# Eight instead of six embedding fields looked up by one-hot matmuls, 32x32 turns on VectorE instead of TensorE transposes, and one-hot columns made partly by ScalarE

**Profiler page.** The page is one execution under the profiler, slowest core; times in us unless marked ns, Lnnn a source line. Parts: engine busy times, 40 slices in busy tenths (PEclk is TensorE's granted clock), DMA queues, the critical chain, the costliest instruction groups (busy, mean ns, idle before and its releaser), DMA issues.

```text
span 414.6 us, 5558 instructions
## 1 busy us (share of the span) xinstructions
PE 370.2 (89%) x2120; PEld 306.5 (74%) x2120; DVE 247.9 (60%) x251; ACT 110.2 (27%) x269; POOL 307.0 (74%) x330
## 2 busy tenths in 40 slices
PE   2894899999999999999999999999999999982662
PEld 1313788888788887888878988789888888862652
DVE  4003656577566787588857888667887678704000
ACT  0632123223132332233322333222333223301011
POOL 6777777777777777777777777777777777777771
PEclk9999999999599998899978999779999799985555
DMA  6039953329633368523696235872433323233231
GB/s 150 7 77 342 372 181 28 28 26 286 211 45 30 24 145 267 130 27 28 125 254 162 28 27 126 237 181 25 28 29 25 27 27 27 28 25 27 26 26 12
DMA packets 35004, 40.16 MB, mean 97 GB/s; under 512 B 10067, under 2 KB 29073, under 8 KB 34211
## 3 DMA queue, kind: packets, MB, share of 16 engines
q0 software_dynamic: 10240, 10.51, 25.8%
q1 hardware_dynamic: 20323, 29.04, 20.6%
q10 hardware_dynamic: 4416, 0.27, 0.6%
HBM read 39.71 MB, written 0.08 MB: 96 GB/s over the span
## 4 chain that ended last, share of the span: by engine, by line
PE 73%; DMA 9%; POOL 8%; issue 4%; ACTq 3%; DVE 1%; ACT 1%; POOLq 0%; DVEq 0%
PE looked_ps L592 36%; PE shared_ps L576 15%; PE tableT_ps L562 8%; POOL emb L288 8%; PE hidden_ps L629 6%; PE shared_ps L621 5%; DMA emb<-in_L_rec_tables,row_index 4%; DMA digits_dram<-digit_rows 3%; DMA digit_bc<-digits_dram 2%; ACTq L308 1%; PE hidden_ps L548 1%; DVE onehot L439 1%; DVE key L426 1%; ACT digit_rows L318 0%; PE tableT_ps L675 0%
## 5 line engine op out<-in xcount | busy, mean ns | idle before, releaser
L288 POOL DMA_INDIRECT emb<-in_L_rec_tables,row_index x320 | 305.3, 954 | 99.0 <-issue 91.7
L592 PE MATMUL looked_ps<-onehot,parts 128*128 128x512 f32 (+1 forms) x624 | 194.0, 437 | 0.0
L439 DVE TENSOR_TENSOR onehot<-key,group_id_ps 128x2048 fp32r<-128x2048 bf16 x78 | 178.1, 2283 | 16.6 <-PE looked_ps L592 16.1
L592 PEld LDWEIGHTS looked_ps<-onehot,parts 128*128 128x128 f32 (+1 forms) x624 | 114.4, 203 | 17.9 <-issue 0.9
L576 PEld LDWEIGHTS shared_ps<-tw_pair,tableT 128*128 128x128 f32 x600 | 81.7, 202 | 23.0 <-issue 14.5
L576 PE MATMUL shared_ps<-tw_pair,tableT 128*128 128x32 f32 x600 | 79.8, 278 | 10.6 <-DVE parts L446 7.3
L339 ACT ACTIVATE tableT<-tableT_ps 128x512 f32<-128x512 f32 x78 | 46.6, 597 | 107.2 <-PE tableT_ps L562 107.2
L446 DVE TENSOR_TENSOR parts<-shared_ps,parts 128x128 fp32r<-128x128 f32 x78 | 22.7, 291 | 68.5 <-ACT parts L347 68.5
L347 ACT ACTIVATE parts<-shared_ps 128x128 fp32r<-128x128 f32 x78 | 21.6, 277 | 114.4 <-PE shared_ps L576 114.4
L562 PEld LDWEIGHTS tableT_ps<-identity,table 128*128 128x128 f32 x300 | 39.9, 152 | 15.9 <-issue 7.2
L562 PE MATMUL tableT_ps<-identity,table 128*128 128x128 f32 x300 | 49.7, 290 | 0.0
(11 more groups left out here) (68 smaller groups left out, 104.0 us busy)
## 6 DMA issues: line engine op xcount, KB each, us to landing
table<-in_L_rec_tables SPq DMA_DIRECT2D x5, 3072.0 KB
digit_bc<-digits_dram SPq DMA_DIRECT2D x6, 1536.0 KB
emb<-in_L_rec_tables,row_index POOLq DMA_INDIRECT x320, 3.4
table<-in_L_rec_tables SPq DMA_DIRECT2D x1, 2048.0 KB
table<-in_L_rec_tables SPq DMA_DIRECT2D x1, 1024.0 KB, 6.1
table<-in_L_rec_tables SPq DMA_DIRECT2D x6, 53.0 KB
sparse_sb<-in_r_sparse_x SPq DMA_DIRECT2D x1, 208.0 KB, 2.6
tw_all<-in_L_rec_tw ACTq DMA_DIRECT2D x1, 128.0 KB, 22.4
```

The lines of the kernel that those rows point to most:

```text
L288: pool.indirect_dma_start(out=emb[:, n % RING, e * D:(e + 1) * D], out_offset=None, in_=rows_v, in_offset=bass.IndirectOffsetOnAxis(ap=row ...
L439: dve.tensor_tensor(onehot[:, j % SLOTS, :], key[:, s % 2, :], group_id_ps[:, g:g + 1].to_broadcast([P, B]), ALU.is_equal)\
L592: last = pe.matmul(looked_ps[q][:, :], parts[0:rows, j % SLOTS, part, :], onehot[0:rows, j % SLOTS, q * BANK:(q + 1) * BANK], start=g == 0 ...
```

**Starting point.**

- time, median of 3 runs: 415.67 us (415.21 to 416.88)
- span of the profiled execution (its time lies outside this page): 414.6 us
- PE (TensorE matmul) busy: 370.2 us, 89% of the span
- POOL (GpSimd) busy: 307.0 us, 74%
- DVE (VectorE) busy: 247.9 us, 60%
- ACT (ScalarE) busy: 110.2 us, 27%
- mean granted TensorE clock: 0.897

**Computes.**

```python
B, F, D, DENSE, CARD = (2048, 26, 64, 13, 12500)
H_BOT, H_TOP = (8, 16)
dense_out = jnp.maximum(dense_x @ w1 + b1, 0.0) @ w2 + b2
emb = jax.vmap(lambda t, idx: t[idx], in_axes=(0, 1), out_axes=1)(tables, sparse_x)
interaction = jnp.concatenate([emb.reshape(emb.shape[0], -1), dense_out], axis=1)
logits = jnp.maximum(interaction @ tw1 + tb1, 0.0) @ tw2 + tb2
return jax.nn.sigmoid(logits)
```

**Change tried.** The number of fields looked up goes from 6 to 8 (104 steps), that of gathered fields from 20 to 18 (288 indirect DMAs). Gathers go field by field instead of tile by tile, into a ring of 4 whole fields, and the last field has a semaphore for each quarter of the batch. No transpose is left on TensorE: VectorE turns 32x32 blocks of tables, gathered rows, digits and dense values, and the weights become block-diagonal (4 quarters of the partitions x 16 units, 64 columns), with two matmuls of 32 features for each 64-wide row. The one-hot columns of groups 2, 4, 7, 9 and 11 of each table come from VectorE's comparison as before; those of the other 8 come from two passes of ScalarE, |key - group| and then relu(1 - that). The digits and keys are float16 and no longer go through PSUM; the group numbers are read from SBUF. The second layer of the dense MLP is multiplied into its slice of tw1 first. The look-up takes both parts of a bank in succession, and signals each bank.

```diff
-    LOOKED_UP = 6
+    LOOKED_UP = 8
     GATHERED = F - LOOKED_UP
...
-    RING = 2 * CHUNKS
+    RING = 4
+    TURNED = 2
+    LAST_FIELD = GATHERED - 1
...
+    COMPARED = (2, 4, 7, 9, 11)
...
+    FIRST_STEP, STEP, ADD, ISSUED, FIELD, LANDS = 15.0, 2.75, 1.8, 4.3, 20.0, 6.0
+    field_of_step, taken = [], 0
     for j in range(STEPS):
+        here = taken < LAST_FIELD and FIRST_STEP + STEP * j + ADD * taken >= ISSUED + FIELD * (taken + 1) + LANDS
+        field_of_step.append(taken if here else None)
+        taken += here
+    late_fields = range(taken, LAST_FIELD)
...
         def _(pool):
+            for k in range(GATHERED):
+                if k >= RING:
+                    pool.wait_ge(embT_ready, k - RING + 1)
+                for slot in range(TILES):
...
                     pool.indirect_dma_start(
+                        out=emb[:, k % RING, slot * D:(slot + 1) * D], out_offset=None, in_=rows_v,
+                        in_offset=bass.IndirectOffsetOnAxis(ap=row_index[:, at:at + 1].bitcast(u32), axis=0),
+                    ).then_inc(landed, DMA)
...
         def _(act):
+            def make_distance(j):
...
+                act.activation(distance[:, n % 2, :], key[:, s % 2, :], ACT.Abs, bias=bias[:, g:g + 1])\
+                   .then_inc(distance_ready, 1)
+
+            def make_onehot(j):
...
+                act.activation(onehot[:, j % SLOTS, :], distance[:, (made[0] - 1) % 2, :], ACT.Relu, bias=1.0, scale=-1.0)\
+                   .then_inc(onehot_ready, 1)
...
         def _(dve):
+            dve.transpose(digitsT[:, :], digits[:, :, :, :].rearrange("p s k t -> p (s k t)"))\
+               .then_inc(digits_turned, 1)
...
+            def turn_table(j):
...
+                dve.transpose(tableT[:, j % 2, 0:cols].rearrange("p (d k i) -> p d k i", d=DBLKS, i=SUB),
+                              table[:, s % 2, first:first + blocks_of(g), :]
+                              .rearrange("p q (r d i) -> p d (q r) i", r=RUN, d=DBLKS)).then_inc(tableT_ready, 1)
+
+            def compare(j):
...
                 dve.tensor_tensor(onehot[:, j % SLOTS, :], key[:, s % 2, :],
-                                  group_id_ps[:, g:g + 1].to_broadcast([P, B]), ALU.is_equal)\
-                   .then_inc(onehot_ready, 1)
+                                  group_id[:, g:g + 1].to_broadcast([P, B]), ALU.is_equal).then_inc(compared, 1)
...
+            def turn_field(k):
+                dve.wait_ge(gathered[k % RING], fill(TILES * (k // RING + 1)))
...
         def _(pe):
+            def project(j):
...
+                for b in range(blocks):
+                    for d in range(DBLKS):
+                        last = pe.matmul(projected_ps[j % 2][:, b * UNITS:(b + 1) * UNITS], turned[:, d, b, :],
+                                         w_bd[:, (GATHERED + s) * DBLKS + d, :], start=d == 0, stop=d == DBLKS - 1)
...
+                    for part in range(2):
+                        last = pe.matmul(looked_ps[q][:, :], parts[:, j % SLOTS, part, :],
+                                         onehot[:, j % SLOTS, q * BANK:(q + 1) * BANK],
+                                         start=g == 0 and part == 0, stop=g == GROUPS - 1 and part == 1)
+                    last.then_inc(bank_done, 1)
...
+            for j in range(STEPS):
+                if j + LEAD < STEPS:
+                    project(j + LEAD)
+                look_up(j)
...
+                if waiting is not None:
+                    add_field(waiting)
+                waiting = field_of_step[j]
```

More of the change, by code:

```diff
@@ L185, in embedding_mlp_kernel @@
         index_ready = sem("index_ready")
-        digits_ready = sem("digits_ready")
-        digits_in_psum = sem("digits_in_psum")
-        digit_rows_ready = sem("digit_rows_ready")
+        bias_ready = sem("bias_ready")
+        digits_turned = sem("digits_turned")
         digits_stored = sem("digits_stored")
-        digits_loaded = [sem(f"digits_loaded{k}") for k in range(2)]
+        rows_loaded = [sem(f"rows_loaded{k}") for k in range(2)]
+        h_loaded = [sem(f"h_loaded{k}") for k in range(2)]
+        key_ready = sem("key_ready")
+        early_loaded = sem("early_loaded")
         table_loaded = [sem(f"table_loaded{k}") for k in range(2)]
-        early_loaded = sem("early_loaded")
+        gathered = [sem(f"gathered{r}") for r in range(RING)]
+        last_gathered = [sem(f"last_gathered{k}") for k in range(TGS)]
+        embT_ready = sem("embT_ready")
+        field_added = sem("field_added")
+        tableT_ready = sem("tableT_ready")
+        projected = sem("projected")
+        distance_ready = sem("distance_ready")
+        high_ready = sem("high_ready")
+        parts_ready = sem("parts_ready")
+        onehot_ready = sem("onehot_ready")
+        compared = sem("compared")
+        bank_done = sem("bank_done")
+        picked_ready = sem("picked_ready")
+        picked_summed = sem("picked_summed")
+        dense_turned = sem("dense_turned")
+        dense_w_in_psum = sem("dense_w_in_psum")
+        dense_w_ready = sem("dense_w_ready")
         bottom_in_psum = sem("bottom_in_psum")
         bottom_ready = sem("bottom_ready")
[L195 to L207, removed]
+        add_h_ready = sem("add_h_ready")
         others_ready = sem("others_ready")
@@ L212, in embedding_mlp_kernel, with fill, looked_weights @@
         stored = sem("stored")
-        TABLE_LOADS = 2
         EARLY = 4
-        BOTTOM_STAGES = 3
-        SUM_STEP = 3
+        DENSE_STEP = 1
+        SUM_STEP = 1
         KEY_STEP = SUM_STEP + BANKS
-        def fill(sem_value):
-            return sem_value * DMA
+        DENSE_WEIGHTS = 4 + 4 + 4
+        def fill(n):
+            return n * DMA
+        def looked_weights(queue, q):
+            rows = slice(q * SUB, (q + 1) * SUB)
+            queue.dma_start(w_bd[rows, GATHERED * DBLKS:, q * H_TOP:(q + 1) * H_TOP],
+                            tw1_v[:, GATHERED * DBLKS:, :]).then_inc(weights_looked, DMA)
         block = ctx.enter_context(nc.Block())
@@ new lines, in _ @@
+            sp.dma_start(dense_sb[:, :, 0:DENSE], dense_v).then_inc(dense_loaded, DMA)
+            for q in range(QS):
+                sp.dma_start(w1_bd[q * SUB:q * SUB + DENSE, q * H_BOT:(q + 1) * H_BOT], w1)\
+                  .then_inc(dense_weights, DMA)
+                sp.dma_start(b1_sb[q * H_BOT:(q + 1) * H_BOT, :], b1.rearrange("(h o) -> h o", o=1))\
+                  .then_inc(dense_weights, DMA)
+            sp.dma_start(w2T[:, :], w2.rearrange("h d -> d h"), allow_slow_non_contiguous=True).then_inc(dense_weights, DMA)
@@ new lines, in _ @@
+            sp.dma_start(b2_sb[:, :], b2.rearrange("(h o) -> h o", o=1)).then_inc(dense_weights, DMA)
+            sp.dma_start(tw1_dense[:, :], tw1[F * D:F * D + D, :]).then_inc(dense_weights, DMA)
+            sp.dma_start(tb1_row[:, :], tb1.rearrange("(o h) -> o h", o=1)).then_inc(dense_weights, DMA)
+            sp.wait_ge(w_gathered_zeroed, 1)
+            for q in range(QS):
+                sp.dma_start(w_bd[q * SUB:(q + 1) * SUB, 0:GATHERED * DBLKS, q * H_TOP:(q + 1) * H_TOP],
+                             tw1_v[:, 0:GATHERED * DBLKS, :]).then_inc(weights_gathered, DMA)
@@ L261, in _ @@
                 load_table(s)
+                sp.wait_ge(key_ready, (s - 1) * BANKS)
+                load_rows(s)
                 sp.wait_ge(picked_ready, (s - 1) * BANKS)
-                load_digits(s)
+                load_h(s)
             sp.wait_ge(result_ready, 1)
-            sp.dma_start(out_v, result[:, :]).then_inc(stored, DMA)
-            sp.wait_ge(stored, DMA)
+            for k in range(0, T4, 2):
+                sp.dma_start(out_v[k], result[k * SUB:(k + 1) * SUB, :].rearrange("p (q t) -> p q t", q=QS))\
+                  .then_inc(stored, DMA)
@@ L280, in _ @@
                       allow_small_or_imprecise_dtypes=True).then_inc(constants, 1)
[L281 to L284, removed]
-                if n >= RING:
-                    pool.wait_ge(emb_transposed, n - RING + 1)
-                for e, f in enumerate(range(c * PER_CHUNK, (c + 1) * PER_CHUNK)):
+            pool.iota(quarter[:, :, :], [[1, QS], [0, H_TOP]], base=0, channel_multiplier=0,
+                      allow_small_or_imprecise_dtypes=True).then_inc(constants, 1)
@@ L358, in _ @@
             for j in range(LEAD):
-                table_steps(j)
                 high(j)
+            for j in range(LEAD):
+                make_distance(j)
+                make_onehot(j)
+            make_distance(LEAD)
             for j in range(STEPS):
                 if j + LEAD < STEPS:
-                    table_steps(j + LEAD)
-                if chunks_of_step[j]:
-                    copy_chunks(chunks_of_step[j])
-                if j + LEAD < STEPS:
+                    make_onehot(j + LEAD)
@@ L371, in _ @@
             act.wait_ge(head_weights, fill(2))
             act.wait_ge(logits_ready, 2)
```

(149 more changed lines are left out.)

534 lines of the change are left out of this document (265 added, 269 removed).

**Outcome.** The edit cost 6.4% of the run time.

| | before | after |
|---|---|---|
| time, median | 415.52 us | 441.78 us (441.08 to 444.86) |
| ratio | | 1.0638, 95% interval 1.0595 to 1.0681 |
| span of the profiled execution | 414.6 us | 440.6 us |
| mean granted TensorE clock | 0.897 | 0.904 |

The account below looks back on a forecast made before the run. The gather queue was taken to set the end: 4.3 + 288 x 1.25 = 364.3 us, span 372, time about 373.5; TensorE's steps end level, and several us can be added. Forecast 377 us, range 371 to 397.

Parts of the forecast that it names:

- the gather queue sets the end, and never waits for its ring: GpSimd's gathers: issued without a pause, last at 364.3 us, with the same closing stretch giving a span of 372 us.
- the remaining 288 gathers still cost 1.25 us each: GpSimd's queue: one gather every 1.25 us as before, so 32 fewer take away 40 us.
- the strongest rival named: TensorE, ScalarE, VectorE block each other, about 3.8 us a step; ring fills; some 420 us; slower by over 0.5%: 0.03.
- 104 steps of 3.3 us end at 363 to 373 us: TensorE's look-up steps: 104 x 3.3 = 343 us, begun at 20 to 30 us, ending level with the gathers.
- several us: Possible addition for the last sums, the late fields and waits at table boundaries, where ScalarE has three groups in succession.
- the forecast range of 20 to 30: When TensorE's 104 steps begin, in us.
- The prediction's own terms (2.5, 0.7 and 0.2): TensorE's us per step for look-up matmuls, projections and gathered fields, estimated together as 3.3 us.
- four projections: TensorE, each step: 0.13 us each before, perhaps 0.17 with twice the columns, 0.7 us together.
- the look-up's 2.5 us: TensorE, each step: 8 look-up matmuls of 0.311 us, 2.5 us together.
- the 377 us and 364.3 us of the forecast: Whole kernel's forecast time, 377 us, and the start of GpSimd's last gather, 4.3 + 288 x 1.25 = 364.3 us.

**Why the prediction was wrong.**

**That the gather queue sets the end, and never waits for its ring: right.** In the changed kernel GpSimd waited 0.6 us for ring space in all, and the end came 12.5 us after the start of its last gather. That it never waited was luck in part: once the gathers were no longer stretched, it waited 48.1 us for the ring.

**That the remaining 288 gathers still cost 1.25 us each: wrong, and this step decided the outcome.** They cost 1.17 + 0.30 us in the mean. The changed kernel's comparison reads both of its tensors from SBUF, since the group numbers moved there from PSUM, and a gather issued during such a 2.28 us comparison ended only 0.82 us after it: 40 comparisons, 40 long gathers. All gathers together took 65.3 us more than the normal 944 ns each, 62.4 of it in these 40, where the 32 gathers saved give 40. The main cause of the slowdown is this operand. Moved to SBUF in the otherwise untouched kernel before, it alone made 527.0 us out of 416.2, with 78 long gathers for 78 comparisons. Put back in PSUM in the changed kernel (with one bank shared to make room), its longest gather took 1.45 us. The prediction had copied the price of a gather from a kernel in which the comparison took its second operand from PSUM, and it passed over a changed operand whose own instruction got no slower; the cost was on another engine. The trace before already had it in small: 12 of its 320 gathers took 1.02 to 1.44 us, each started during a VectorE instruction of 0.68 to 0.75 us with two SBUF inputs. The Trainium skill has the rule, in "SBUF — State Buffer", section "Who interferes with whom": a VectorE instruction with two SBUF inputs contends with a GpSimd instruction that reads SBUF. The traces agree, with the numbers above; a gather reads its indices from SBUF.

**That the order of the gathers costs nothing: wrong, and the prediction did not raise it.** Most indices of 15 of the 18 gathered fields are held to the last row of their table, so field by field the same row is read over and over. On each DMA engine a gather then took 0.76 us, against 0.33 when successive gathers were for different fields. That did not make the gathers long for GpSimd: with the addresses in the old order they still had a mean of 1169 ns, and the time was 437.8 us, 4 us less. It delayed the loads that the steps need. With the operand back in PSUM and the field order kept, VectorE waited 44.8 us for digits and the kernel took 453.9 us; with the rows spread as well, 2.0 us and 408.7. Both edits, the PSUM operand and the address order, gave 412.1 us. So the strongest rival named (the engines block each other at 3.8 us a step, some 420 us) had the right shape in one respect, slow steps and a full ring, which appeared once the operand was repaired; its cause was the DMA engines, not the three compute engines.

**That 104 steps of 3.3 us end at 363 to 373 us, with several us behind them: too low by 11 to 21 us (29 to 39 in the changed kernel itself), and behind them came 25.9.** In the changed kernel the last look-up matmul started at 402.0 us; with nothing but the address order put back, at 382.6. With both the PSUM operand and the old address order the steps ended at 384 us, and this run is judged here. The start, 22.7 us (23.2 in the changed kernel), lay in the forecast range of 20 to 30. A step that nothing disturbs is cheaper than estimated, 2.74 us. The prediction's own terms (2.5, 0.7 and 0.2) add up to 3.4, not 3.3; and it priced four projections by the mean of one record, though a step before has nearly eight (600 / 78), two for each float32 matmul. That the 0.7 us is near the 0.81 measured is luck; the look-up's 2.5 us came out at 1.93. The timeline of TensorE near the end of the kernel with both the PSUM operand and the old address order (start us, us):

```profile
365.12 1.00 PE L606 MATMUL projected_ps<-w_bd,tableT 128*128 128x64 f32 x8
365.93 2.09 PE L622 MATMUL looked_ps<-onehot,parts 128*128 128x512 f32 x8
367.86 1.00 PE L606 MATMUL projected_ps<-w_bd,tableT 128*128 128x64 f32 x8
...
378.23 5.72 PE L622 MATMUL looked_ps<-onehot,parts 128*128 128x512 f32 x24
388.00 6.98 PE L669 MATMUL hidden_ps<-add_h,picked_sum 128*128 128x16 f32 x32 [4.05 <-DVE picked_sum L499]
394.82 10.48 PE L629 MATMUL hidden_ps<-w_bd,embT 128*128 128x64 f32 x48
```

From 365.12 to 367.86 is one step: 0.81 us of projection and 1.93 of look-up. But 360.9 us from the first look-up to the last make 45.1 us a table, where 13 x 2.74 is 35.6. The rest is the gathered fields (1.9 us of matmuls each) and the gap at each table boundary, with the lower clock behind it (0.66 in the 5 us after one of them, 1.00 around). The prediction named that gap and left it inside "several us"; giving VectorE group 0, so that ScalarE no longer had groups 12, 0 and 1 in succession, took 25.6 us off the time (408.67 to 383.03, both with rows spread and the PSUM operand), where 8 to 20 had been expected. And behind the last look-up come, as the last lines show, 4 us of VectorE, then 7 us of matmuls for the picked sums and 10.5 us for three late fields, both at a granted clock of 0.5 (the 1.2 GHz level), and 4 us for the head: 25.9 us from the start of the last look-up matmul to the end.

With all three removed (operand in PSUM, rows spread, group 0 on VectorE) the kernel took 383.0 us and its last gather started at 367.6: near the 377 us and 364.3 us of the forecast. That the last gather started there says that the sum over the gathers was sound, and that the price in it was that of another kernel. The agreement of the total is luck: in this run the end follows 26.0 us after the last look-up matmul, at 355.9, and the chain at the end is TensorE's and VectorE's, not the gathers'. These rows are not the ones that the indices ask for, so 383.0 us is not the time of a usable kernel. What the whole costs with the given indices in a by-field order that avoids the repeated row was not tried.

**What to carry to other kernels.**

When an operand moves between PSUM and SBUF, look at what it does to the other engines, GpSimd above all: the price of GpSimd's work is valid only for the VectorE operands beside which it was measured, and an instruction whose own time stays at 2.28 us can stretch another's from 0.94 to 2.96. One gather of 1.44 us among many of 0.94 is worth a look at what ran beside it. Look at the index data of a gather, not only at its count and bytes; many equal rows close in time cost the DMA engines here up to 0.81 us a gather instead of 0.14, and the loads of digits that shared them paid. When a repair makes a kernel slower, as the PSUM operand did here (441.8 to 453.9 us), look for the second cause that the first had throttled, and test the two together.

**What the runs showed of the hardware.**

- While a comparison of 128x2048 with two SBUF operands runs, a gather that is already under way is not stretched by it (34 in the changed kernel: 29 took at most 1.0 us, and 5 had started in one of the short instructions below). The comparison takes its own 2.28 us either way (2281 and 2275 ns), and holds the gather that starts during it until 0.81 to 0.82 us after its end: 40 of 40 in the changed kernel, 78 of 78 in the kernel before with this one operand moved, while with one operand in PSUM no gather took over 1.46 us in any run. VectorE instructions of 0.68 to 0.75 us with two SBUF inputs do the same: in the kernels before and after all 24 gathers of 1.02 to 1.44 us behind the first had started in one and ended 0.81 to 0.83 us after it. A gather that started more than 0.54 us into one took no more than 1.0 us.
- Gathers of 128 rows of 256 B took each DMA engine 0.14 us with the rows spread over the first 8192 of a table, 0.33 to 0.35 with mostly repeated rows where successive gathers are for different tables, and 0.76 to 0.81 with mostly the same row in 16 successive gathers. That equal addresses are what is slow is shown by the spreading of the rows; where in the memory the time goes no run here shows.
- While the DMA engines served such gathers, a load of digits on another queue landed after 24.1 us in the median; with the rows spread, after 12.4 us.
